# Last attention, norms and last feed-forward in another order, with the router's exponential as a power on GpSimd

**Profiler page.** One profiled execution on the slowest core, in us unless ns is written; L12 is line 12 of the kernel. 1 busy time (PEld: TensorE's weight loads), 2 busy tenths in 40 slices (PEclk: granted clock), 3 DMA queues, 4 the chain that ended last, 5 costly groups with the idle time before them and its releaser, 6 DMA issues.

```text
span 192.1 us, 4417 instructions; the slowest of 8 cores (189.9 to 192.3 us)
## 1 busy us (share of the span) xinstructions
PE 169.4 (88%) x1656; PEld 125.7 (65%) x1656; DVE 116.7 (61%) x377; ACT 85.1 (44%) x209; POOL 45.0 (23%) x66
## 2 busy tenths in 40 slices
PE   7879989977799989898998999999798988888991
PEld 7658867856479987897755434242596455577991
DVE  0288998880876468555398667660434776544653
ACT  2146778873135941140401645568201677515220
POOL 8177294100300101288490000000013000020001
PEclk9999999999999999999999699999999999999999
DMA  4800746008940000000000000000000000000000
GB/s 143 262 7 3 257 183 231 0 3 276 297 181 5 0 0 0 3 3 0 2 3 0 0 5 0 0 0 5 0 0 3 0 0 3 0 3 0 2 0 14
DMA packets 1284, 9.11 MB, mean 47 GB/s; under 512 B 240, under 2 KB 496, under 8 KB 752
## 3 DMA queue, kind: packets, MB, share of 16 engines
q1 hardware_dynamic: 1264, 8.84, 13.6%
HBM read 8.77 MB, written 0.07 MB: 46 GB/s over the span
## 4 chain that ended last, share of the span: by engine, by line
PE 49%; issue 15%; DVE 14%; ACT 8%; POOL 7%; DMA 5%; SPq 0%; POOLq 0%; DVEq 0%; ACTq 0%
PE PS L539 38%; DMA of_third<-in_third 5%; PE PS L591 3%; PE PS L841 3%; POOL QB L1104 2%; ACT PR L931 2%; POOL QB L1109 2%; DVE PR L1219 2%; DVE QB L1356 1%; DVE least L1233 1%; DVE acc L1407 1%; PE PS L753 1%; PE PS L775 1%; PE PS L552 1%; ACT PT L917 1%
## 5 line engine op out<-in xcount | busy, mean ns | idle before, releaser
L539 PE MATMUL PS<-of_second 128*128 128x128 f32 x202 | 26.9, 279 | 2.2 <-DVEq L1275 1.1
L539 PEld LDWEIGHTS PS<-of_second 128*128 128x128 f32 x202 | 24.3, 192 | 6.0 <-issue 2.4
L1254 DVE TENSOR_REDUCE d_top<-PS 128x2 f32<-128x512 f32 x32 | 20.3, 687 | 6.8 <-PE PS L539 6.5
L1115 POOL TENSOR_TENSOR rstd<-ve,neghalf 128x1 f32<-128x1 f32 x9 | 5.0, 555 | 78.7 <-DVE ve L1298 78.7
L539 PE MATMUL PS<-QB,d_qs 32*128 32x512 f32 x64 | 20.8, 671 | 0.0
L539 PE MATMUL PS<-QB,d_k 32*128 32x512 f32 x64 | 20.3, 676 | 0.3 <-DVE d_top L1254 0.3
L931 ACT ACTIVATE PR<-PR,least 128x256 f32<-128x256 f32 x32 | 16.0, 500 | 8.9 <-DVE least L1219 8.8
L539 PE MATMUL PS<-k_all,QB 128*128 128x256 f32 x64 | 16.4, 387 | 2.1 <-POOL QB L1095 1.3
L979 ACT ACTIVATE PR<-PS 128x512 f32<-128x512 f32 x16 | 9.1, 597 | 16.1 <-PE PS L539 15.9
L917 ACT COPY PT<-PS 128x512 f32<-128x512 f32 (+1 forms) x23 | 12.5, 542 | 4.5 <-PE PS L841 3.5
L539 PEld LDWEIGHTS PS<-k_all,QB 128*128 128x128 f32 x64 | 11.1, 190 | 4.3 <-POOL QB L1095 1.7
(11 more groups left out here) (210 smaller groups left out, 317.7 us busy)
## 6 DMA issues: line engine op xcount, KB each, us to landing
of_sixth<-in_sixth SPq DMA_DIRECT2D x1, 3456.0 KB, 14.6
of_fourth<-in_fourth SPq DMA_DIRECT2D x1, 2056.0 KB, 10.0
of_fifth<-in_fifth SPq DMA_DIRECT2D x1, 1057.0 KB, 6.3
of_third<-in_third SPq DMA_DIRECT2D x1, 1025.0 KB, 9.1
of_first<-in_first SPq DMA_DIRECT2D x1, 586.0 KB, 4.5
of_second<-in_second SPq DMA_DIRECT2D x1, 320.0 KB, 7.0
d_w<-in_fifth SPq DMA_DIRECT2D x16, 4.0 KB
out<-X SPq DMA_DIRECT2D x1, 64.0 KB, 1.6
```

Of the source, the lines that this page charges most:

```text
L539: return pe.matmul(o, l, r, start=start, stop=stop, skip_group_check=True)
L1115: pool.tensor_tensor(rstd[:, q:q + 1], ve[:, q:q + 1], neghalf[:, :], ALU.pow).then_inc(rstd_new, 1)
L1254: dve.tensor_reduce(d1_top[:, g % 2, qt, :, at:at + 1].rearrange("p j w -> p (j w)"), PS[:, k, :].rearrange("p (j t) -> p j t", j=2), AX.X ...
```

**Old kernel.**

| what | value |
|---|---|
| time, median of 3 runs (lowest to highest) | 194.68 us (193.98 to 195.59) |
| the profiled execution's own time | 194.24 us |
| its span on the slowest core | 192.3 us |
| PE busy | 169.4 us (88%) x1656 |
| DVE busy | 116.7 us (61%) x377 |
| ACT busy | 85.1 us (44%) x209 |
| POOL busy | 45.0 us (23%) x66 |

**Reference program.**

```python
def _layernorm(x, axis=-1, eps=1e-05):
    m = jnp.mean(x, axis=axis, keepdims=True)
    v = jnp.var(x, axis=axis, keepdims=True)
    return (x - m) / jnp.sqrt(v + eps)
...
    # second cross attention: 16 heads of 8, 64 context rows and the 128 rows themselves as keys
    scores = jnp.einsum('bhnd,bhkd->bhnk', q, k) / jnp.sqrt(jnp.float32(d))
    first = jnp.tanh(gate) * jnp.ones_like(scores[..., :1])
    rest = jax.nn.softmax(scores[..., 1:], axis=-1)
    attn = jnp.concatenate([first, rest], axis=-1)
    out = jnp.einsum('bhnk,bhkd->bhnd', attn, v)
...
    # second feed-forward: 8 routed experts, two taken per row, and one shared
    shared = jax.nn.silu(xt @ sg_w.T) * (xt @ su_w.T) @ sd_w.T
    logits = xt @ router_w.T + routing_bias
    probs = jax.nn.sigmoid(logits)
    topk_p, topk_idx = jax.lax.top_k(probs, TOP_K)
    topk_p = topk_p / jnp.sum(topk_p, axis=-1, keepdims=True)
    ...
    g = jnp.einsum('th,eih->tei', xt, wg)
    u = jnp.einsum('th,eih->tei', xt, wu)
    h = jax.nn.silu(g) * u
    y = jnp.einsum('tei,ehi->teh', h, wd)
    routed = jnp.einsum('te,teh->th', w, y)
```

**Patch.**

- Last attention: VectorE copies three of each group's four transposed heads (before, two, and the very last one), ScalarE one. The copy of a group's fourth head comes after the next group's minima and exponentials; the value copy on ScalarE (x1_valued) comes ahead of its remaining copy in the second group. The load of the Silu table stands in the attention, after the last head's copies.
- Norms: the epsilon is a third constant triple in the input of bn_aggr, so the variance comes out with it; the addition is gone.
- Last feed-forward: four ups go ahead (before, two, with the third next), over four PSUM banks; each later round issues the down first and then an up. The router's exponential is a power of e on GpSimd in place of ScalarE's activation, of logits negated on VectorE; the hidden tiles stand around choice and gates in another order.

```diff
@@ -51,6 +51,7 @@
 X1B = -(-X1K // P)
 
 HIDS = 3
+F1_AHEAD = 4
 FIRST_MASKS = 3
 RING = 8
 
@@ -155,6 +156,8 @@
         if g >= 2:
             steps.append(("x1_output", g - 2))
         steps += [("x1_exp", h + n) for n in range(G4)]
+        if g > 0:
+            steps.append(("x1_copy", h - 1))
         steps.append(("x1_block", h))
         if g == G4 - 1:
             steps.append(("x1_output", g - 1))
@@ -162,18 +165,17 @@
         if g == 0:
             steps.append(("x1_keyed", 2))
         steps += [("x1_copy", h), ("x1_copy", h + 1)]
-        if g == G4 - 1:
-            steps += [("x1_taken", g - 2), ("x1_taken", g - 1), ("x1_copy", h + 2)]
-        else:
-            steps.append(("x1_copy", h + 2))
-            if g == 0:
-                steps.append(("x1_keyed", 3))
-            if g == 2:
-                steps.append(("x1_taken", 0))
-        steps.append(("x1_copy", h + 3))
         if g == 1:
             steps.append(("x1_valued",))
-    return steps + [("x1_block", H - 1), ("x1_back", 0), ("x1_output", G4 - 1), ("x1_taken", G4 - 1)]
+        if g == G4 - 1:
+            steps += [("x1_taken", g - 2), ("x1_taken", g - 1)]
+        steps.append(("x1_copy", h + 2))
+        if g == 0:
+            steps.append(("x1_keyed", 3))
+        if g == 2:
+            steps.append(("x1_taken", 0))
+    return steps + [("x1_block", H - 1), ("x1_copy", H - 1), ("x1_back", 0), ("table", "Silu"), ("x1_output", G4 - 1),
+                    ("x1_taken", G4 - 1)]
 
 
 def norm(kind, q):
@@ -246,22 +248,22 @@
     yield ("f1_turn",)
     yield ("f1_logits",)
     yield ("f1_exp",)
-    yield ("table", "Silu")
-    for e in range(2):
+    for e in range(F1_AHEAD):
         yield ("f1_up", e)
         yield ("f1_silu", e)
+    yield ("f1_hidden", 0)
     yield ("f1_choose",)
-    yield ("f1_hidden", 0)
+    yield ("f1_hidden", 1)
     yield ("f1_gates",)
-    yield ("f1_hidden", 1)
-    for e in range(2, E + 3):
-        if e <= E:
-            yield ("f1_up", e)
-            yield ("f1_silu", e)
-        yield ("f1_down", e - 2)
-        if e <= E:
-            yield ("f1_hidden", e)
-        yield ("f1_weigh", e - 2)
+    yield ("f1_hidden", 2)
+    for e in range(E + 1):
+        yield ("f1_down", e)
+        if e + F1_AHEAD <= E:
+            yield ("f1_up", e + F1_AHEAD)
+            yield ("f1_silu", e + F1_AHEAD)
+        if e + HIDS <= E:
+            yield ("f1_hidden", e + HIDS)
+        yield ("f1_weigh", e)
     yield from norm("f1", 0)
 
 
@@ -313,6 +315,7 @@
 
 SCORES, TURNS, OUTS, REST = (0, 1, 2), (3, 4), (5,), (6, 7)
 YS = (5, 3, 4)
+F1_UPS = (0, 1, 2, 7)
 D1_TURN, D1_O = (6,), (5,)
 D1_UP = ((0, 1, 2, 3, 4, 7), (0, 1, 2))
 D1_DOWN = ((3, 4, 7), (0, 1, 2, 3, 4, 7))
...
@@ -438,12 +441,13 @@
         onb = sb("onb", [P, D], BF16)
 
         y = sb("y", [P, QT, D])
-        st = sb("st", [P, QT, 6])
+
+        st = sb("st", [P, QT, 9])
         mv = sb("mv", [P, QT, 2])
-        ve = sb("ve", [P, QT])
         rstd = sb("rstd", [P, QT])
         spare = sb("spare", [P, 1])
         neghalf = sb("neghalf", [P, 1])
+        euler = sb("euler", [P, 1])
         plain = sb("plain", [P, P])
 
         arrived = {p: sem("arrived_" + p) for p in PACKS}
@@ -883,7 +887,7 @@
 
             def f1_up(e):
                 pe.wait_ge(arrived["sixth"], N_IN)
-                i = banks.take(pe, ("f1_h", e), SCORES)
+                i = banks.take(pe, ("f1_h", e), F1_UPS)
                 for j, w in enumerate((wg, wu)):
                     for t in range(HH):
                         o = (j * HH + t) * P
@@ -1028,20 +1032,16 @@
                 act.copy(on[:, 0, :], onb[:, :]).then_inc(on_new, 1)
                 tile_out(("ot", "x1", 0), OT[:, 0, :])
 
-            def f1_exp():
-                act.wait_ge(rt_in, QT + 1)
-                act.activation(le[:, :], lg[:, :], ACT.Exp, scale=-1.0).then_inc(rt_out, 1)
-
             def f1_silu(e):
                 i = banks.await_full(act, ("f1_h", e))
-                if e >= 2:
-                    banks.await_read(act, ("f1_h", e - 2))
-                act.activation(sg[:, e % 2, :], PS[:, i, 0:HH * P], ACT.Silu).then_inc(sg_new, 1)
+                if e >= F1_AHEAD:
+                    banks.await_read(act, ("f1_h", e - F1_AHEAD))
+                act.activation(sg[:, e % F1_AHEAD, :], PS[:, i, 0:HH * P], ACT.Silu).then_inc(sg_new, 1)
 
             part = {"a0_project": a0_project, "exps": exps, "table": table, "turn": turn, "values": values, "x0_exp": x0_exp,
                     "x0_placed": x0_placed, "f0_tanh": f0_tanh, "f0_hidden": f0_hidden, "d1_projected": d1_projected,
                     "d1_down": d1_down, "d1_gather": d1_gather, "d1_on_turn": d1_on_turn,
-                    "lambda": lambdas, "x1_context": x1_context, "f1_exp": f1_exp, "f1_silu": f1_silu,
+                    "lambda": lambdas, "x1_context": x1_context, "f1_silu": f1_silu,
                     "x0_turned": lambda q: tile_out(("x0_x", q), x0_xT[:, q, :]),
                     "x0_backed": lambda q: tile_out(("ot", "x0", q), OT[:, q, :]),
                     "f0_turned": lambda q: tile_out(("f0_x", q), fT[:, q, :]),
@@ -1066,6 +1066,7 @@
                 pool.wait_ge(p_chain, nlink[0])
 
             pool.memset(neghalf[:, :], -0.5)
+            pool.memset(euler[:, :], 2.718281828459045)
             pool.memset(a0_vals[:, :, :, :], 0.0)
             pool.memset(x0_vb[:, :, :, :], 0.0).then_inc(zeroed, 1)
             pool.memset(d1_top[:, :, :, :, :], 0.0)
@@ -1112,11 +1113,11 @@
 
             def var(kind, q):
                 pool.wait_ge(var_new, VARS[(kind, q)])
-                pool.tensor_tensor(rstd[:, q:q + 1], ve[:, q:q + 1], neghalf[:, :], ALU.pow).then_inc(rstd_new, 1)
+                pool.tensor_tensor(rstd[:, q:q + 1], mv[:, q, 1:2], neghalf[:, :], ALU.pow).then_inc(rstd_new, 1)
 
             def var_both(kind):
                 pool.wait_ge(var_new, VARS[(kind,)])
-                pool.tensor_tensor(rstd[:, :], ve[:, :], neghalf[:, :].to_broadcast([P, QT]), ALU.pow).then_inc(rstd_new, 1)
+                pool.tensor_tensor(rstd[:, :], mv[:, :, 1], neghalf[:, :].to_broadcast([P, QT]), ALU.pow).then_inc(rstd_new, 1)
 
             def normed(kind, q):
                 if (kind, q) not in XB_STEPS:
@@ -1132,6 +1133,10 @@
                 for q in range(QT):
                     normed(kind, q)
 
+            def f1_exp():
+                pool.wait_ge(rt_in, QT + 1)
+                pool.tensor_tensor(le[:, :], euler[:, :].to_broadcast([P, E]), lg[:, :], ALU.pow).then_inc(rt_out, 1)
+
             def x1_context():
                 pool.wait_ge(arrived["fifth"], N_IN)
                 pool.tensor_copy(x1_offs[:, :], V["x1_b"].to_broadcast([P, P])).then_inc(offs_new, 1)
...
@@ -1170,6 +1176,8 @@
 
             def a0_project():
                 dve.memset(plain[:, :], 1.0).then_inc(plain_new, 1)
+                mark(dve.memset(st[:, :, 6:8], 0.0))
+                mark(dve.memset(st[:, :, 8:9], D * EPS))
                 dve.wait_ge(arrived["first"], N_IN)
                 i = banks.await_full(dve, "a0_q")
                 link(dve.tensor_scalar(q_neg[:, 0, :], PS[:, i, 0:T], V["a0_bq"], -SCALE, ALU.add, ALU.mult))
@@ -1293,9 +1301,8 @@
 
             def var(kind, q):
                 src = onb[:, :] if kind == "x1_in" else y[:, q, :]
-                link(dve.bn_stats(st[:, q, :], src))
-                link(dve.bn_aggr(mv[:, q, :], st[:, q, :]))
-                dve.tensor_scalar(ve[:, q:q + 1], mv[:, q, 1:2], EPS, None, ALU.add).then_inc(var_new, 1)
+                link(dve.bn_stats(st[:, q, 0:6], src))
+                dve.bn_aggr(mv[:, q, :], st[:, q, :]).then_inc(var_new, 1)
 
             def normed(kind, q):
                 dve.wait_ge(rstd_new, VARS[(kind, q)])
@@ -1307,12 +1314,12 @@
                 src = [y[:, q, :] for q in range(QT)]
                 if kind == "d1_in":
                     src = [PS[:, banks.await_full(dve, ("y", kind[:2], q)), 0:D] for q in range(QT)]
-                mark(dve.bn_stats(st[:, 0, :], src[0]))
-                link(dve.bn_stats(st[:, 1, :], src[1]))
+                mark(dve.bn_stats(st[:, 0, 0:6], src[0]))
+                link(dve.bn_stats(st[:, 1, 0:6], src[1]))
                 mark(dve.bn_aggr(mv[:, 0, :], st[:, 0, :]))
-                link(dve.bn_aggr(mv[:, 1, :], st[:, 1, :]))
-                dve.tensor_scalar(ve[:, :], mv[:, :, 1], EPS, None, ALU.add).then_inc(var_new, 1)
+                dve.bn_aggr(mv[:, 1, :], st[:, 1, :]).then_inc(var_new, 1)
                 if kind == "d1_in":
+                    dve.wait_ge(var_new, VARS[(kind,)])
                     for q in range(QT):
                         dve.scalar_tensor_tensor(out=y[:, q, :], in0=src[q], scalar=mv[:, q, 0:1], in1=V["d1_g"],
                                                  op0=ALU.subtract, op1=ALU.mult).then_inc(
@@ -1472,7 +1479,8 @@
 
             def f1_logits():
                 i = banks.await_full(dve, "f1_r")
```

(13 more changed lines are left out.)

**After the run.** New time over old: 0.9864, so faster.

The changed kernel takes 192.04 us (median of 4 runs, 191.62 to 192.48), the kernel before 194.72 us (4 runs): a ratio of 0.9864, with a 95% interval of 0.9834 to 0.9895. That is 2.7 us less, where 3.4 us less were forecast. The profiled execution of the changed kernel took 192.35 us.

A forecast was written before the change was run, and what follows sets the result against it. No engine is full for long; hand-overs between TensorE, VectorE and ScalarE set the pace. Attention -1.0, feed-forward -1.7 and norms -1.1 us: 194.7 - 3.8 = 190.9, with hand-overs 191.3 us, range 189.7 to 193.4.

The forecast's parts named there:

- the 0.4 us taken off for hand-overs: Whole kernel: some hand-overs between engines swallow part of the 3.8 us gain, so 191.3 us in place of 190.9.
- five of eleven norms in full: Norms: each loses a small VectorE step of about 0.22 us; some are hidden, five count in full, -1.1 us.
- the norms before the last two transposes would be hidden by the filler matmuls: Norms before the last two turns: fixed filler matmuls, which are not shortened, hide the saved step of about 0.22 us.
- The other place that the prediction named: Norms behind GpSimd's masks: the saved VectorE step of about 0.22 us is hidden there.
- nine experts need 9 x 1.34 = 12.05 us, and the difference to 13.74 goes: Last feed-forward: TensorE issues an expert every 1.34 us, nine need 12.05 us against 13.74; removing the difference gives -1.7 us.
- The table load was named first among what the new order removes: Last feed-forward: missing table load, four ups ahead and the late last down together remove the difference, -1.7 us.
- 0.8 us for the group in which ScalarE copied the values: Last attention: taking the fourth copy and value copy from between minima and exponentials gains 0.8 us in that group.
- 0.4 us for each of two others: Last attention: the new order of copies gains 0.4 us in each of two other groups.
- took back 0.6 us for an output that waits for a copy behind four minima: Last attention: VectorE's added load and the third output's wait for a copy behind four reductions cost 0.6 us; net -1.0 us.
- The strongest way to slower: VectorE's copies delay each attention round by 0.7 us, the power holds up gates, fillers eat norms: about 196.8 us; slower 0.04.
- the bounds of 0.7 and 2.8 us: Last feed-forward: the router's power has eight columns; two take 0.69 us, so its time lies between 0.7 and 2.8 us.

**Why the prediction was right, and where it was not.**

**The main cause.** The kernel is 2.7 us faster (192.04 against 194.72 us), mainly because of two things. The norms lost one small VectorE step of about 0.2 us: with that alone six stretches that hold norms shrank by 0.21, 0.15, 0.39, 0.37, 0.18 and 0.18 us and another grew by 0.10, 1.38 us in all, and the kernel took 193.2 against 194.54 us. And the last feed-forward's stretch shrank from 14.78 to 13.69 us, by 1.09 us, 0.93 of it by the order of ups and downs alone: with four ups ahead TensorE goes on to the first down without a wait, where before the first two downs waited for their hidden tiles. The attention gave 0.22 us. The prediction said 191.3 us, 3.4 less; its range, 189.7 to 193.4, holds the time. Taken by its terms, two were too large, the attention's by 0.8 and the feed-forward's by 0.6 us, and the norms' was too small by 0.3 us; the first two alone would have put it 1.4 us off, and the norms' excess and the 0.4 us taken off for hand-overs happened to stand against them. That the total came within 0.7 us is in part luck.

**The norms: 1.1 us forecast, 1.38 us measured.** The prediction counted five of eleven norms in full, at 0.22 us. With the addition removed alone, eight of the eleven shortened their stretch, by about 0.2 us each and one of them by less; three did not. One clause is wrong: that the norms before the last two transposes would be hidden by the filler matmuls. The two norms ahead of the last attention gave 0.37 us and the one right ahead of the last feed-forward 0.18 us. Before the first of these transposes TensorE sat idle for 0.75 us waiting for VectorE, and the trace showed that. The other place that the prediction named does hide one: ahead of the second transpose before the last layer the power waits for GpSimd's mask products, and starts 1.36 us after bn_stats with and without the addition. The 0.10 us that another stretch grew by start at one place, in the last layer's first attention: in every kernel with the shorter norms VectorE stands idle for 0.50 us ahead of the first step that writes `on` from `d_o`, in every kernel without them for 0.15 us, and what follows comes 0.10 us later. What VectorE waits for there is not shown.

**The feed-forward: 1.7 us forecast, 1.09 us measured.** The step "nine experts need 9 x 1.34 = 12.05 us, and the difference to 13.74 goes" was mis-sized. After the change the products take 12.64 us. Two things are in between. With a fourth bank for the down products they ran without a gap from 171.06 us to 183.40 us (core 0): 12.34 us, so 0.29 us of the 0.6 us were never to be had. Pace times count left out the two ends: the next up followed the first after 0.97 us instead of 0.89, and the last down ended 0.19 us after its share of the pace. The other 0.30 us are a wait of the last down for its bank, which is freed by a weighted sum that stands behind the last hidden tile on VectorE; the fourth bank removed that wait and brought 0.13 us, as the last sum then stands behind VectorE's other sums.

**The table load was named first among what the new order removes; the order alone did most of it.** In the kernel before, the load did stand in the way: the first Silu (176.55) comes 0.12 us behind its end, and the first down (177.54) waits for the hidden tile made from it. Core 7:

```profile
175.15 1.28 ACT L946 ACT_TABLE_LOAD   x1
...
176.55 0.64 ACT L1039 ACTIVATE sg<-PS 128x256 f32<-128x256 f32 x2
...
177.54 0.71 PE L539 MATMUL PS<-of_sixth,hid 128*128 128x128 f32 x4 [0.20 <-DVE hid L1496]
```

With the exponential and the load left on ScalarE and only the order changed, the stretch is 13.85 us, against 13.69 us with the power and the moved load as well. The load takes 1.28 us, but four ups take 3.82 us, and the first hidden tile was there 0.6 us before the first down. So under the new order the power and the moved load bring 0.16 us together; what moving the load would bring under the old order was not measured. The Trainium skill, "ScalarE: Activation LUTs", section "What ACT_TABLE_LOAD costs", puts a switch at 1283 ns for the load and 1380 ns for a drain. The trace agrees on the load (1.28 us) and shows no drain of that length here: with only the order changed the load starts at 172.70 us, right behind an activation of 0.21 us that began at 172.47, and the next activation at 173.99 us.

**The attention: 1.0 us forecast, 0.22 us measured; the main miss.** The prediction gave 0.8 us for the group in which ScalarE copied the values, 0.4 us for each of two others, and took back 0.6 us for an output that waits for a copy behind four minima. The first and the last of these came: from the start of one group's scores to the next group's, 4.37 us became 3.58 us (-0.79), and the last group, from its scores to the last transpose back, went from 7.18 to 7.77 us (+0.59). With that one copy back on ScalarE ahead of the exponentials the attention took 20.17 instead of 20.77 us, 0.82 us less than the 20.99 before. What failed is the 0.4 us twice. Taking the second and the last group for the two others: in the second the exponentials do start earlier (1.43 instead of 1.71 us after the group's scores), yet the next group's scores come after 3.58 us, where it was 3.60. The third transpose of that group now starts 1.70 us after the exponentials do, where it was 1.42: it waits, TensorE idle for 0.16 us, for VectorE's copy of the group before, which has moved behind the minima. That the PSUM bank of that copy is what it waits for follows from the three banks in turn; a kernel without that wait was not run. In the last group the earlier exponentials (1.44 instead of 1.77 us after the scores) go under in the output's wait.

**The strongest way to slower**, VectorE falling behind by 0.7 us in each round, did not come: no round got longer but the last, and that for one copy's place. The power for eight columns took 1.65 us, between the bounds of 0.7 and 2.8 us, and TensorE has no wait for the gates anywhere in the stretch.

**What stays open.** The stretches account for 2.69 us where the times differ by 2.7 us; the times are of the slowest core, with its falls of the clock, and scatter by more than the two figures differ. With the feed-forward alone changed the time fell by 1.5 to 1.9 us, of which its stretch holds 1.09 us. The attention's order alone measured 0.3% slower (195.03 against 194.54 us), though its own stretch is 0.22 us shorter and the later ones are unchanged; the difference seen in its profile is in the part that waits for the loads, and that this explains the times is argued, not shown.

**What to carry to other kernels.**

Before removing a slow step, such as a table load, ask whether enough independent work can be issued ahead of it: here four products in flight hid it, and moving it, together with the router's exponential, brought only 0.16 us more. A small step on a chain through several engines counts in full where a row behind it shows an engine idle for it (0.75 us became 0.39 us here); count these rows, not the fillers in the code. When work moves to a less busy engine, look at what it now stands behind in that engine's order, and which bank or output waits for it.

**What the runs showed of the hardware.**

TensorE's granted clock falls on single cores at places that change from run to run, and costs as much as a part of this change. On the slowest core of the changed kernel it was halved (0.50, that is 1.2 of 2.4 GHz) for some microseconds, after TensorE had been busy 1.16 of 2 us and then 0.06 us from 44 to 45 us; the stretch between the two sums of the first attention took 13.76 us there instead of 12.34. Windows of core 7: stretch, us, busy us (instructions) of PE, PEld, DVE, ACT, POOL, the granted clock, DMA share, GB/s.

```profile
42.00:44.00 2.00, 1.16 (x8) 0.84 (x8) 0.94 (x4) 1.89 (x7) 0.00 (x0) 1.00 0.32 69
44.00:46.00 2.00, 0.96 (x37) 0.94 (x40) 0.00 (x0) 0.73 (x2) 0.00 (x0) 0.70 1.04 318
46.00:48.00 2.00, 2.00 (x45) 1.83 (x37) 0.00 (x0) 0.21 (x1) 0.00 (x0) 0.50 1.01 359
```

In the profile before, core 7 had its fall between 105 and 110 us (0.66 over that window), though TensorE had been busy 4.50 of the 5 us ahead of it, and the stretch from the second transpose before the last layer to that layer's first norm, 49.43 us on the cores at full clock, took 50.77 us there: 1.3 us that a comparison of this stretch on this core alone would have credited to the change. In the last feed-forward the granted clock of some cores reads 0.81, between the two. Windows of core 7 of the changed kernel with the third group's last copy back on ScalarE, whose stretch took 14.20 instead of 13.69 us:

```profile
178.00:180.00 2.00, 2.00 (x21) 2.00 (x20) 1.92 (x6) 0.38 (x1) 0.00 (x0) 1.00 0.02 4
...
182.00:184.00 2.00, 2.00 (x17) 2.00 (x17) 0.84 (x3) 0.38 (x1) 0.00 (x0) 0.81 0.00 0
```

GpSimd's power goes by columns: 0.56 us for one, 0.70 us for two, 1.65 us for eight. And bn_aggr over nine numbers instead of six takes 0.20 instead of 0.18 us, so the epsilon as a third triple costs 0.02 us where the addition took about 0.2 us.
